# Four encoder layers, a state-space block and a mixture of experts on one core: the path from the last scan to the first and last expert rearranged

## What was changed

- z of channel tiles 2 and 3 of unit 7 stays in the buffers `xin` in which it is made: no store, no load, and its Silu comes right behind that of tiles 0 and 1.
- Unit 7's output products run by channel tile over four banks (one of the ring, three of the scan's), which then join the ring.
- The router reads the logits in PSUM, makes the candidate index in one operation (iota is stored less 8), writes the reciprocal straight to the row that is scattered, and no longer multiplies it by the mask of valid tokens (tokens without a slot are out of bounds of the scatter anyway).
- The fillers of `WARM_END` become (18, 18, 20, 6, 28, 16), at new places: before, between and behind the waits for unit 7's first two normalisations, before the running counts, behind the last index, and behind the scatter.
- Expert 0's up pass follows the first 512 slots; the other 32 transposes follow it. SP issues the five slot loads in one row.
- Weights 4, 5 and 6 (both layers of expert 2, first layer of expert 3) are loaded beside unit 6's scan.
- The second-layer weights of expert 7 go to the first-layer tiles of expert 6 (`e1[0]`), from the end of expert 7's up pass on.
- Planner constants and two other filler counts change.

```diff
-PARTS = (-62.09, 62.7, 95.45, 172.74)
+PARTS = (-62.09, 62.7, 95.18, 172.74)
-HEAD_ADD = (-59.0, -58.5, -51.84, -50.84)
+HEAD_ADD = (-59.0, -58.2, -51.54, -50.54)
-K_SUM = 6.52
+K_SUM = 6.3
-TR2 = -3.52
+TR2 = -3.72
-TR_DVE = -2.14
+TR_DVE = -2.18
-WARM_WO = (2, 0, 0, 0)
+WARM_WO = (0, 0, 0, 0)
-WARM_IN = (4, 0, 0)
+WARM_IN = (6, 0, 0)
-WARM_END = (8, 8, 0, 8)
+WARM_END = (18, 18, 20, 6, 28, 16)
...
+        second = lambda n: ([x[:].rearrange("p k n -> p (k n)").rearrange("p (f d) -> p f d", f=8) for x in e1[0]]
+                            if n == E - 1 else [x[:] for x in e2])
...
+        def gate(u, c):
+            return xin[c % 2][:, 0:512] if u == NU - 1 and c >= 2 else zt[c % 2][:]
...
+            def last_products(u):
+                yield post_at(u) + 4.0
+                outs = []
+                for t in range(4):
+                    bank, freed = (ring.take() if t == 0 else (da[t - 1], None))
...
+                    ring.give(bank, S("bo"), 4 * u + t + 1)
+                pe.wait_ge(S("cm"), by_dve(64 * NU - 1))
+                pe.wait_ge(S("sc"), 64 * NU)
+                for c in range(4):
+                    pe.wait_ge(S("gm"), 4 * u + c + 1)
+                    for t in range(4):
+                        ins = pe.matmul(outs[t][:, 0:D], yas[u][:, c, t * 128:(t + 1) * 128], wo[:, c, :],
+                                        start=(c == 0), stop=(c == 3))
...
+                        if u == NU - 1 and k == 0:
+                            if freed:
+                                pe.wait_ge(*freed)
+                            for n in range(2):
+                                idle(WARM_END[n], bank)
+                                pe.wait_ge(S("lnp_b"), 9 * u + 3 * n + 3)
...
-                                         spare=(WARM_END if u == NU - 1 else WARM_OUT)[1] if k == 0 else 0)
+                                         spare=0 if k else WARM_END[2] if u == NU - 1 else WARM_OUT[1])
...
+            def slots_turned(j, spare):
...
+                    if spare:
+                        pe.wait_ge(S("rd"), 5 * NU)
+                        idle(WARM_END[4], bank)
+                        pe.wait_ge(S("d_sc"), 16 * NTILE)
+                        idle(WARM_END[5], bank)
+                        spare = False
...
+            slots_turned(0, True)
             expert_up(0)
+            for j in range(1, 5):
+                slots_turned(j, False)
...
-                    v.tensor_copy(lg, where["rg", u][:, 0:4 * E].rearrange("p (t e) -> p t e", t=4)).then_inc(S("rd"), 1)
+                    lg = where["rg", u][:, 0:4 * E].rearrange("p (t e) -> p t e", t=4)
+                    v.tensor_reduce(mx, lg, AX.X, ALU.max).then_inc(S("rd"), 1)
...
-                    n = own.tick(v.tensor_scalar(em, nl, 0.0, -float(E), ALU.is_ge, ALU.mult))
-                    v.wait_ge(S("dve"), n)
-                    n = own.tick(v.tensor_tensor(cd, em, row(C["iota8"][:]), ALU.add))
+                    n = own.tick(v.scalar_tensor_tensor(out=cd, in0=nl, scalar=0.0, in1=row(C["iota8"][:]), op0=ALU.is_ge,
+                                                        op1=ALU.mult))
...
-                    v.tensor_tensor(bb[:, :, 2 * D], sm_, val, ALU.mult)
...
             for n in range(1, E):
                 lows(n)
+                if n == E - 1:
                     low_second(n)
+                scaled(n - 1)
+                if n < E - 1:
+                    low_second(n)
+                finish(n - 1)
...
+                        if u == NU - 1 and c >= 2:
+                            yield P - 8.9
+                            e.wait_ge(S("zi"), q + 1)
+                            e.activation(gate(u, c), gate(u, c), ACT.Silu).then_inc(S("zs"), 1)
+                            continue
...
-                if n:
+                if n == E - 1:
+                    e.wait_ge(S("w1"), 4 * GROUPS + 8 * n)
+                elif n:
                     e.wait_ge(S("w2"), 4 * GROUPS + 3 * n)
-                copy(flat(e2[0]), raw[(2 * n + 1) % 4]).then_inc(S("e2h"), 1)
+                copy(second(n)[0].rearrange("p f d -> p (f d)"), raw[(2 * n + 1) % 4]).then_inc(S("e2h"), 1)
...
                 for i in range(3):
                     expert(i)
+                for i in range(4, 7):
+                    yield ahead(20.0 + 5.0 * i)
+                    expert(i)
...
-            for j in range(3):
+            for j in range(5):
                 slots(j)
             tokens(0)
-            for j in range(3, 5):
-                slots(j)
             expert(3)
```

More of the change, by code:

```diff
@@ L790, in steps @@
                                           skip_group_check=True).then_inc(S("adp"), 1)
+            def last_products(u):
[3 more added lines that the diff above has]
+                    bank, freed = (ring.take() if t == 0 else (da[t - 1], None))
+                    where["wou", 4 * u + t] = bank
+                    outs.append(bank)
+                    if freed:
[8 more added lines that the diff above has]
+                                        start=(c == 0), stop=(c == 3))
+                        if c == 3:
+                            ins.then_inc(S("wou"), 1)
             def unit_output():
                 for u in range(NU):
-                    for t in range(4):
+                    if u == NU - 1:
+                        yield from last_products(u)
+                    for t in range(4 if u < NU - 1 else 0):
                         yield post_at(u) + 4.0 + 2.0 * t
@@ L800, in unit_output @@
                         if t == 0:
-                            idle((WARM_END if u == NU - 1 else WARM_OUT)[0], bank)
+                            idle(WARM_OUT[0], bank)
                         pe.wait_ge(S("gm"), 4 * u + 4)
@@ L821, in unit_output @@
                         pe.wait_ge(*freed)
-                    idle((WARM_END if u == NU - 1 else WARM_OUT)[2], bank)
+                    idle(WARM_OUT[2] if u < NU - 1 else 0, bank)
                     pe.wait_ge(S("rc"), 2 * u + 2)
@@ L828, in unit_output @@
                     ins.then_inc(S("rp"), 1)
-                    ring.give(bank, S("rd"), 5 * u + 1)
+                    ring.give(bank, S("rd"), 5 * u + 2)
                     yield post_at(u) + 48.0
@@ L1228, in unit_output @@
                     yield P + 46.0
-                    lg, nl, ex, em, cd, mk, ps_, po, pf = [rt[:, n, :, :] for n in range(9)]
+                    nl, ex, cd, mk, ps_, po, pf = [rt[:, n, :, :] for n in (1, 2, 4, 5, 6, 7, 8)]
                     mx, sm_, best, own_, val, lin = [r1[:, n, :] for n in range(6)]
@@ L1291, in low_second @@
                 v.wait_ge(S("e2h"), n + 1)
-                v.tensor_tensor(flat(e2[1]), raw[(2 * n + 1) % 4], flat(e2[0]).bitcast(F32),
-                                ALU.subtract).then_inc(S("e2l"), 1)
+                high, low = [x.rearrange("p f d -> p (f d)") for x in second(n)]
+                v.tensor_tensor(low, raw[(2 * n + 1) % 4], high.bitcast(F32), ALU.subtract).then_inc(S("e2l"), 1)
             def experts_ahead():
@@ L1711, in applied, with slots_high @@
                                  scale=ors[0:M, i, :]).then_inc(S("na"), 1)
-            for q in range(10):
-                j, k = divmod(q, 2)
-                e.wait_ge(S("tr3"), GROUPS + q + 1)
-                copy(xT[0][:, k, j * 512:(j + 1) * 512], where["xtr", q][:]).then_inc(S("tr3h"), 1)
+            def slots_high(j):
+                for k in range(2):
+                    q = 2 * j + k
+                    e.wait_ge(S("tr3"), GROUPS + q + 1)
+                    copy(xT[0][:, k, j * 512:(j + 1) * 512], where["xtr", q][:]).then_inc(S("tr3h"), 1)
+            slots_high(0)
             hidden(0)
+            for j in range(1, 5):
+                slots_high(j)
             for n in range(1, E):
@@ L2245, in sp_program @@
                     tokens(n + 1)
-                if n + 2 < E:
-                    expert(2 * n + 4)
-                    expert(2 * n + 5)
+                for i in range(2 * n + 4, 2 * n + 6):
+                    if 7 <= i < 2 * E:
+                        expert(i)
             for i in range(2):
```

62 lines of the change are left out of this document (36 added, 26 removed).

## The program it belongs to

```python
x = x + LN(encoder(LN(x)))      # 4 layers: linear attention (16 heads of 16), MLP 256-1024-256
x = x + LN(adapters(LN(x)))     # x @ W + gated low-rank adapters (8 of rank 16)
x = x + LN(mamba_block(LN(x)))  # below
x = x + LN(experts(LN(x)))      # below

def mamba_block(x):
    x_in, z = split(x @ W_in)                   # 512 channels each
    xc = silu(conv4(x_in))
    dt, B, C = split(xc @ W_x)
    delta = softplus(dt @ W_dt + b_dt)
    for s in range(16):                         # h is 512 x 16, over 1024 tokens
        h = h * exp(delta * A) + delta * xc * B;  y = sum_s(h * C)
    y = (y + xc * D) * silu(z)
    return layernorm(x + y @ W_out) * gamma + beta

def experts(t):                                 # 4096 tokens, 8 experts, 320 slots each
    probs = softmax(t @ gate_w); e = argmax(probs)
    pos = cumsum(onehot(e)) - 1                 # tokens with pos >= 320 get nothing
    return probs[e] * (relu(t @ w1[e]) @ w2[e])   # 256-1024-256
```

## The kernel as it stood

| | us |
|---|---|
| median of 3 runs | 2873.57 (2864.51 to 2875.72) |
| the profiled execution | 2869.39 |
| its span, first to last instruction | 2868.1 |
| TensorE busy | 2357.5 (82%) |
| VectorE busy | 1905.4 (66%) |
| GpSimd busy | 1751.1 (61%) |
| ScalarE busy | 1611.5 (56%) |
| mean granted TensorE clock | 0.904 |

### One profiled run, no edit

How to read it: one execution, slowest core, us unless ns; L and a number is a source line. 1 busy time by engine, 2 the same in 40 slices (tenths; PEclk the granted TensorE clock), 3 DMA queues, 4 the chain that set the end, 5 groups by cost and what they waited for, 6 DMA issues and landing times. The chain is left out here.

```text
span 2868.1 us, 39074 instructions
## 1 busy us (share of the span) xinstructions
PE 2357.5 (82%) x12584; PEld 1907.8 (67%) x12584; DVE 1905.4 (66%) x3971; ACT 1611.5 (56%) x3627; POOL 1751.1 (61%) x1987
## 2 busy tenths in 40 slices
PE   6999997798979858788989876989798676666498
PEld 5888886596868745676778755877687532121397
DVE  4333234678577766887388667786787678889365
ACT  4555666576656555666376555765666555534143
POOL 1111123397669873897279846995598658678155
PEclk8999999899979878999999888999999878779699
DMA  4436223222223132232213233231231232222242
GB/s 155 188 129 229 92 78 129 79 93 85 97 70 100 59 107 86 78 111 73 102 42 115 56 116 94 82 115 67 75 94 38 70 119 66 78 61 77 77 169 79
DMA packets 124471, 274.84 MB, mean 96 GB/s; under 512 B 9277, under 2 KB 64189, under 8 KB 114668
## 3 DMA queue, kind: packets, MB, share of 16 engines
q1 hardware_dynamic: 120684, 264.41, 28.5%
q0 software_dynamic: 3584, 7.92, 0.7%
HBM read 216.46 MB, written 59.00 MB: 96 GB/s over the span
## 5 line engine op out<-in xcount | busy, mean ns | idle before, releaser
L1886 POOL TENSOR_TENSOR sb_sc<-sb_bc,sb_du 128x512 f32<-128x512 f32 x512 | 666.0, 1307 | 112.5 <-issue 48.2
L1899 POOL TENSOR_TENSOR sb_ya<-sb_ya,sb_sc 128x512 f32<-128x512 f32 x384 | 497.3, 1296 | 47.3 <-DVE sb_sc L1177 47.2
L644 PE MATMUL ps<-sb_w,sb_fa 128*128 128x256 f32 x2048 | 491.1, 383 | 3.1 <-DVE sb_g1xb L915 1.6
L644 PEld LDWEIGHTS ps<-sb_w,sb_fa 128*128 128x128 f32 x2048 | 375.2, 192 | 46.9 <-DVE sb_g1xb L915 1.9
L1637 ACT ACTIVATE ps<-sb_dl,sb_aneg 128x512 f32<-128x512 f32 x512 | 350.7, 689 | 97.6 <-DVE sb_sc L1177 88.4
L1165 DVE TENSOR_TENSOR_SCAN ps<-ps,sb_hl,sb_sc 128x512 f32<-128x512 f32 x240 | 307.3, 1284 | 69.7 <-ACT ps L1637 62.5
L1165 DVE TENSOR_TENSOR_SCAN ps<-ps,sb_sc 128x512 f32<-128x512 f32 x240 | 293.1, 1224 | 75.6 <-ACT ps L1637 72.6
L1177 DVE TENSOR_TENSOR sb_sc<-ps,sb_bc 128x512 f32<-128x512 f32 x480 | 322.6, 673 | 0.0
L1515 ACT ACTIVATE sb_fa<-ps,sb_b1n 128x256 f32<-128x256 f32 x512 | 211.6, 465 | 154.2 <-PE ps L428 154.0
L789 PE MATMUL ps<-sb_sc,sb_pack 128*128 128x512 f32 x256 | 163.0, 744 | 93.8 <-DVE sb_sc L1177 84.1
L1771 POOL TENSOR_SCALAR sb_g_rs<-sb_g_ss 128x2 f32<-128x2 f32 x148 | 30.6, 207 | 310.5 <-ACT sb_g3xh L1403 95.3
(11 more groups left out here) (386 smaller groups left out, 6271.4 us busy)
## 6 DMA issues: line engine op xcount, KB each, us to landing
sb_bc<-b_and_c SPq DMA_DIRECT2D x128, 512.0 KB, 4.9
sb_w<-w_parts SPq DMA_DIRECT2D x15, 2048.0 KB, 7.6
sb_wq<-w_qkv_parts SPq DMA_DIRECT2D x15, 1536.0 KB
sb_w<-in_w SPq DMA_DIRECT2D x16, 1024.0 KB
sb_raw<-in_mw SPq DMA_DIRECT2D x16, 1024.0 KB, 9.6
gate_z<-sb_xin SPq DMA_DIRECT2D x32, 256.0 KB, 2.3
sb_zt<-gate_z SPq DMA_DIRECT2D x32, 256.0 KB, 4.7
expert_in<-sb_bb SPq DMA_DIRECT2D x5, 1032.0 KB, 11.8
```

The source lines that it names most:

```text
L644: ins = pe.matmul(acc[:, v * D:(v + 1) * D], fa[i % 3][:, h * 256 + v * 128:h * 256 + (v + 1) * 128], w2[:, 2 * f + h, :], start=(f == 0 a ...
L1886: p.tensor_tensor(db[m % RING], bc[:, i % 3, 0, :], dus[u][:, c, :], ALU.mult).then_inc(S("bm"), 1)
L1899: p.tensor_tensor(yas[u][:, c, :], yas[u][:, c, :], db[m % RING], ALU.add).then_inc(S("ad"), 1)
```

## Timing with the edit

Run time went down by 0.51%.

The changed kernel took 2852.36 us (median of 16 runs, 2846.17 to 2868.03) against 2868.79 for the kernel before (median of 16, 2860.59 to 2876.78) beside it. The ratio is 0.9949, with a 95% interval of 0.9933 to 0.9966: 15 us faster, 10 to 19 by the interval. It lies inside the range and on the side that was forecast, 4 us above the forecast. The profiled execution took 2847.63, near the fast end of its runs.

What follows compares the result with a forecast made beforehand. From 2674 us a serial chain of normalisations, router, scatter and slot load, then expert matmuls on TensorE, was taken to bound the kernel. Terms summed to -23.5 us: 2845.9 profiled, 2850.1 as median, 2848 forecast; range 2836 to 2862.

Steps and rivals of the forecast that it cites:

- z and the output products: Unit 7's last adds and output products: extra Silus cost 1.15 us, four banks without evictions save more; gain 6.8 us.
- Normalisations: Fillers between the three normalisations after unit 7: hidden with 1.7 us to spare, cost 0, bounds 0 and +5.1 us.
- clock 1.00 through the normalisations: Sign of being right: TensorE at full clock during the 18.1 us of normalisations behind the output products.
- Transposes and logits: Between normalisations and router: free banks and full clock cut 7.27 us to 3.8; gain 3.45, at half clock 1.0.
- Router: From logits to running counts: a copy and a step gone, fewer fillers, 4.30 to 1.8 us; gain 2.5, half clock 1.2.
- Scatter and first slots: From last index to first slot transpose: 10.7 us unchanged, fillers hidden; cost 0, all at half clock +8.0 us.
- rival (a): In the tail, fillers at half clock hold TensorE's queue; slower than before, +1.9 us, 2873 us; chance 0.06.
- First expert: Expert 0 behind the first slots: products start 6.2 us earlier, the other 32 transposes follow in 3.6; gain 2.6 us.
- The end: Last down pass: the gap of 4.4 us goes and the pass shortens by 2.7 at full clock; gain 7.1 us.
- Weights ahead: Three 1 MB weight loads moved into unit 6's scan: cost 0, up to +5 us if two broadcasts are delayed.
- Constants: Planner constants and filler counts in 16 layers and 8 units: -1 us, bounds -7 and +4.
- Transposes and the clock: Skill rule that transposes don't hold the clock, so expert 1 would slow; prediction sided with the trace; rival 2857 us, chance 0.04.

Runs made afterwards that it cites:

- end_only: The kernel before with only the last expert's second-layer weights moved to the free first-layer tiles; 2859.37 us, ratio 0.9965 to the kernel before.
- z_by_dram: The changed kernel with z of the last two channel tiles again through DRAM; first Silu to last addition 20.15 us.
- silu_unit6: The changed kernel with the two Silus of unit 7's kept z moved to the gap between units 6 and 7; 19.35 us to the last addition.
- fewer_last: The changed kernel with 16 instead of 28 fillers behind the last index; index to first transpose 10.86 us.
- by_token_tile: The changed kernel with the four-bank output products in the old order, by token tile; first Silu to last addition 21.51 us.
- turn_all_first: The changed kernel with all 40 transposes ahead of expert 0; first product 7.7 us behind the first transpose, then 144.9 us to the end.

## Review

### Why the prediction was right, point by point

*What bounds.* Right. The gain that can be placed lies in the serial path from 2643 us on, 224.8 to 204.3 and 204.7, a gain of 20.3, where the sum had 22.5 without the constants.

*z and the output products.* Right in size: 6.8 forecast, 7.2 and 6.4 found. The Silus cost 1.04 of the 1.15, and the adds took 1.25 longer at half clock, of the 1.5. The agreement to 0.4 is luck in part: the changed kernel's code took 20.2 to 22.3 here, and that of before 28.8 and, in end_only, 27.4, so the gain lies between 5.0 and 8.5 by the clock. And it is right for a partly wrong reason: the text counted on the early z, and z_by_dram shows that by channel tile the late one would have done as well, without the Silus' 1.0.

*Normalisations.* Right in time, 18.2, not in its sign: "clock 1.00 through the normalisations" did not come. Behind a pause of 3.08 the clock was at 0.50 from 2676.1 to 2679.4, the third set of fillers ended 1.9 later than at full clock, and the 1.7 to spare were used up. In silu_unit6 and fewer_last the same fillers overran by 1.3, within the bounds.

*Transposes and logits.* Right, 3.44 of 3.45, in eight of nine profiles to 0.1; in by_token_tile the clock had fallen and they took 5.02.

*Router.* 2.5 forecast, 1.6 and 2.5 found: the clock fell at 2686.2 in the one profile, behind the logits' small products, and was full in the other. Over the nine profiles the gain is 0.8 to 2.5.

*Scatter and first slots.* The step that failed. It had 10.7 us "unchanged in length", with the fillers "hidden by 0.7 and 0.25", taken at 0 with +8.0 as its upper bound; it took 12.72 and 12.78. Two things showed in its place. In the first profile the clock was at 0.50 from 2686.2 until some 6 us into the first set; the 88 instructions took 12.83 where 10.7 were free, and the transposes waited behind them, 1.9 us behind the landed slots. The margin was computed at the full clock, although the clock was likely to be low there: the router's VectorE work leaves TensorE idle for 2.4 us, and in the second profile the clock fell to 0.50 behind that pause, 0.7 us into the set. The prediction's own rival (a) named 1.3 us of half clock as the point from which this set is late (from its slack of 0.7 it is 1.5), and should have charged it to the sum; its sign of being wrong, fillers that end behind the wait they fill, came here. In the second profile the fillers took 11.72, a microsecond too long by themselves, but the slots landed 5.8 us behind SP's issue instead of 3.8 and were waited for 1.0 more: the load's length, taken from one profile of before, was the term that was too small. Why one part of it lands late in half of the profiles stays open.

*First expert.* 2.6 forecast. First transpose to first product: 2.6 and 2.7 us, where the sum had 2.8. Slots to the end less the 7.4 of end_only: 153.3 - 7.4 - 143.1 = 2.8. Against the changed kernel's own loads and clock the order is worth 1.6 to 1.9.

*The end.* 7.1 forecast, 7.4 found.

*Weights ahead.* Right, 0. *Constants.* -1 forecast, and no gain can be seen. Instruction for instruction, the ten profiles with the new constants stood 1.1 us ahead of to 1.0 us behind the kernel before at 60 us of the span, the three others with the old ones 0.7 ahead to 0.7 behind; in total not settled.

*The total.* -23.5 forecast for the profiled execution, -21.8 found, 16.4 between the medians of the first comparison and 22.6 in the second. The last stretch repeats to 1.4 us over three profiles; the stretch ahead of it ended (at unit 7's first early Silu) anywhere from 2641.6 to 2664.2 in the ten profiles with the new constants, which differ little or not at all up to there. It is not the constants alone that spread it: end_only, whose code is that of before up to there, stood 6.8 us behind before at 300 us of the span and 1.6 at 2600. So 16.4 and 22.6 may both be 20.3 seen through that spread; this is not shown, and a share of the constants is not excluded.

*Transposes and the clock.* The rule that transposes do not carry the clock (the Trainium skill, TensorE: Matmul & The Clock Gate, Part 4) is again against the rows: the clock stayed at 1.00 through the 32 transposes between 2713.1 and 2716.8 and in expert 1's pass behind them, 7.28 us for 48 products, and in turn_all_first through 7.7 us of transposes alone, while the pause of 3.08 ahead of 2675.57 was followed by a fall.

### What to carry to other kernels

A filler stands in an in-order queue: size it so that at half the clock it still ends before what it waits for, and look for the row in which fillers end and real work begins with no idle between. Such a row shows who ended last in this profile only: take a second one before calling it the cause. When a product needs several late inputs, order it by input over several banks before buying earlier inputs; the first inputs' products hide the last ones' way. A function of ScalarE that needs its own table goes where the table is loaded already and the engine waits.

### What the hardware showed that was not expected

The kernel before had medians of 2868 to 2870 us in three comparisons and 2877 in a fourth, while the changed kernel stood at 2852 and 2855; ratios taken in one place (0.9949) and in another (0.9914) have intervals that don't meet. An interval covers the runs of one comparison, not the next one's. Within a comparison the time goes broadly with the mean granted clock: of the changed kernel's 16 runs, the fastest had 0.915 and the slowest 0.902.

The load of the first 512 slots, with five loads in a row, landed 3.8 to 3.9 us behind its issue in six profiles and 4.6 to 5.8 in six: one signal of 16 was late, the other 15 never.
